# An attention and mixture layer on eight cores: fewer weight loads at the start, an expert product one chunk earlier, and a wait split by expert

**Profiler page.** How to read it: one execution, slowest core, us unless ns; L and a number is a source line. 1 busy time by engine, 2 the same in 40 slices (tenths; PEclk the granted TensorE clock), 3 DMA queues, 4 the chain that set the end, 5 groups by cost and what they waited for, 6 DMA issues and landing times.

```text
span 626.3 us, 8750 instructions; the slowest of 8 cores (614.6 to 626.3 us)
## 1 busy us (share of the span) xinstructions
PE 473.8 (76%) x2855; PEld 236.5 (38%) x2855; DVE 254.6 (41%) x645; ACT 227.4 (36%) x728; POOL 27.8 (4%) x56
## 2 busy tenths in 40 slices
PE   0659999998778776777669486595688568889984
PEld 0224444444444445656434142242343234333331
DVE  3000013334666664333214151533637771454553
ACT  0113330002656665232445273444646302233233
POOL 2011000000000000000201010010100000000000
PEclk9989999999999997796877697877989978999897
DMA  7459715005100004435299775945918100112222
GB/s 103 74 100 149 139 27 108 1 1 101 34 2 1 0 2 68 77 60 95 39 151 170 129 120 92 160 76 111 165 29 177 44 1 1 58 77 105 98 100 100
DMA packets 10716, 49.26 MB, mean 79 GB/s; under 512 B 1949, under 2 KB 3104, under 8 KB 8433
## 3 DMA queue, kind: packets, MB, share of 16 engines
q0 software_dynamic: 7152, 38.12, 36.3%
q1 hardware_dynamic: 3522, 10.60, 4.6%
HBM read 77.38 MB, written 9.45 MB: 139 GB/s over the span
## 4 chain that ended last, share of the span: by engine, by line
PE 47%; DMA 24%; DVE 11%; ACT 10%; issue 6%; POOL 1%; DVEq 0%; ACTq 0%; POOLq 0%
DMA scr<-wuaug 14%; PE pb L334 8%; PE pb L293 6%; PE pb L473 5%; PE pb L1045 5%; PE pb L368 4%; DMA xstg<-xtok 4%; DMA axA<-xT 3%; DMA wg<-wk 3%; ACT scr L404 2%; ACT scr L409 2%; PE pb L595 2%; PE pb L565 2%; PE pb L427 1%; DVE scr L547 1%
## 5 line engine op out<-in xcount | busy, mean ns | idle before, releaser
L293 PE MATMUL pb<-axA,wg 128*128 128x512 bf16 x224 | 57.3, 398 | 29.0 <-DMA axA<-xT 23.3
L404 ACT ACTIVATE scr<-pb,mxb 128x64 bf16<-128x64 f32 x128 | 42.1, 329 | 94.8 <-DVE mxb L399 94.8
L473 PE MATMUL pb<-wg,scr 128*65 128x512 bf16 x112 | 37.8, 494 | 44.7 <-DMA scr<-wuaug 37.8
L728 PE MATMUL pb<-wg,axD 128*128 128x512 bf16 x256 | 62.4, 388 | 5.8 <-DVE iostg L745 5.2
L1045 PE MATMUL pb<-wg,axC 128*128 128x512 bf16 x240 | 58.2, 386 | 8.1 <-ACT iostg L1087 8.1
L368 PE MATMUL pb<-axA,wg 128*128 128x512 bf16 x224 | 53.6, 379 | 1.1 <-DVE axC L341 1.1
L334 PE MATMUL pb<-wg,axA 128*128 128x512 bf16 x224 | 53.6, 379 | 0.0
L681 ACT ACTIVATE axD<-pb,ddbuf 128x64 bf16<-128x64 f32 x128 | 46.6, 383 | 15.1 <-DVE ddbuf L670 14.9
L687 ACT ACTIVATE axD<-pb,ddbuf 128x64 bf16<-128x64 f32 x128 | 47.2, 390 | 0.0
L298 ACT ACTIVATE axD<-pb,smallsb 128x512 bf16<-128x512 f32 x32 | 22.0, 688 | 65.5 <-PE pb L290 65.5
L293 PEld LDWEIGHTS pb<-axA,wg 128*128 128x128 bf16 x224 | 22.4, 102 | 58.8 <-issue 35.7
(11 more groups left out here) (171 smaller groups left out, 738.8 us busy)
## 6 DMA issues: line engine op xcount, KB each, us to landing
wg<-wct POOLq DMA_DIRECT2D x8, 2048.0 KB, 16.5
out<-iostg SPq DMA_DIRECT2D x16, 512.0 KB, 2.6
axA<-xT POOLq DMA_DIRECT2D x4, 1024.0 KB, 11.9
wg<-wk POOLq DMA_DIRECT2D x4, 512.0 KB, 6.2
wg<-wv POOLq DMA_DIRECT2D x1, 2048.0 KB, 27.7
wg<-wq POOLq DMA_DIRECT2D x1, 2048.0 KB, 15.0
wg<-wo POOLq DMA_DIRECT2D x1, 2048.0 KB, 16.0
xstg<-xtok POOLq DMA_DIRECT2D x8, 256.0 KB, 12.1
```

What stands on the lines that cost most here:

```text
L293: st=(kc == 0): t.matmul(o, a, b, start=st, stop=False))
L404: sc.activation(o, i_, AF.Exp, bias=b, scale=1.0))
L473: st=(kc == 0): t.matmul(o, a, b, start=st, stop=False))
L728: st=(kc == 0): t.matmul(o, a, b, start=st, stop=False))
```

**Timings so far.**

- time, median of 2 runs: 626.85 us (626.33 to 627.37)
- profiled execution, its own time: 628.98 us
- its span (slowest core, core 2): 626.3 us
- spans of the 8 cores: 614.6 to 626.3 us
- granted TensorE clock, mean by core: 0.899 to 0.904
- PE busy: 473.8 us (76%)
- DVE, ACT busy: 254.6 us (41%), 227.4 us (36%)
- chain that ended last: PE 47%, DMA 24%, DVE 11%, ACT 10%, issue 6%
- of it, DMA `scr<-wuaug` (last of the expert loads): 14%
- of it, DMA `xstg<-xtok`, `axA<-xT`, `wg<-wk`: 4%, 3%, 3%

**Computes.**

```python
q, k, v = split_heads(x@Wq.T+bq), split_heads(x@Wk.T+bk), split_heads(x@Wv.T+bv)   # 16 heads of 64
alpha = softmax over (l, f) of (k@W0 - 0.5*sum(k*k))      # W0: 64x64 per head
N, D  = alpha.T @ v, sum over l of alpha
phi   = softmax over f of (q@W0)
x     = layernorm(x + ((phi@N) / (phi@D + 1e-6)) @ Wo.T + bo)
# one of 8 experts is picked per batch element, by the moments of x
idx   = argmin_e losses(mean(x), mean(x*x), disc_mu[e], disc_sigma[e])
h     = relu(x @ down_W[idx] + down_b[idx])
y     = (h @ up_W[idx] + up_b[idx]) @ conv_W[idx].T + conv_b[idx]
out   = layernorm(x + x @ base_W.T + base_b + y)
```

**Modification.** Three edits. The key weights come in two loads of 4096 columns, not in four of 2048, and their semaphores `gxb` and `gxc` go. The second expert product is emitted after chunk 6 of the chunk loop, not after chunk 7. Each scaled identity raises the semaphore, and the first eight selection matmuls wait each for their own, where one wait for all eight stood.

```diff
-        emi("gpsimd", lambda g: g.dma_start(wg[:, 0:2048], wk[:, 0:2048]), "g1", 16)
+        emi("gpsimd", lambda g: g.dma_start(wg[:, 0:4096], wk[:, 0:4096]), "g1", 16)
         emi("gpsimd", lambda g: g.dma_start(axA[:, 0:4096], xT[:, 0:4096]), "g1", 16)
         wait("gpsimd", "g1", cnt["g1"])
-        emi("gpsimd", lambda g: g.dma_start(wg[:, 2048:4096], wk[:, 2048:4096]),
+        emi("gpsimd", lambda g: g.dma_start(wg[:, 4096:8192], wk[:, 4096:8192]),
             "gx", 16)
         wait("gpsimd", "gx", cnt["gx"])
-        emi("gpsimd", lambda g: g.dma_start(wg[:, 4096:6144], wk[:, 4096:6144]),
-            "gxb", 16)
-        wait("gpsimd", "gxb", cnt["gxb"])
-        emi("gpsimd", lambda g: g.dma_start(wg[:, 6144:8192], wk[:, 6144:8192]),
-            "gxc", 16)
-        wait("gpsimd", "gxc", cnt["gxc"])
         emi("gpsimd", lambda g: g.dma_start(axA[:, 4096:8192], xT[:, 4096:8192]),
             "xq1", 16)
...
-            if i == 2:
+            if i == 4:
                 wait("tensor", "gx", gx_all)
-            if i == 4:
-                wait("tensor", "gxb", gxb_all)
-            if i == 6:
-                wait("tensor", "gxc", gxc_all)
...
-            if c in (3, 7):
+            if c in (3, 6):
                 emit_me_next()
...
+        ve_mid_e = {}
         for e in range(E):
-            emi("vector", lambda v, e=e: v.tensor_scalar(
+            ve_mid_e[e] = emi("vector", lambda v, e=e: v.tensor_scalar(
                 mid128[:, e * 128:e * 128 + 128], identb_s[:],
-                maskbc[:, e:e + 1], None, ALU.mult),
-                "ve" if e == E - 1 else None)
+                maskbc[:, e:e + 1], None, ALU.mult), "ve")
...
         wait("tensor", "ga", gd_dw)
-        wait("tensor", "ve", ve_mid)
         wait("tensor", "sc", sc_x2_done)
         for c in range(C):
             for e in range(E):
+                if c == 0:
+                    wait("tensor", "ve", ve_mid_e[e])
```

More of the change, by code:

```diff
@@ L129, in build_program @@
         for k in ("pe", "sc", "ve", "sd", "gp", "g0", "ga", "gb",
-                  "gc", "gw", "g1", "gx", "gxb", "gxc", "xq1", "xq2", "xq3",
-                  "g2", "s0",
+                  "gc", "gw", "g1", "gx", "xq1", "xq2", "xq3", "g2", "s0",
                   "sx0", "sx1", "sx2", "sx3", "so0", "so1", "sm", "sm2", "sm3"):
@@ L135, in build_program @@
                    gc=0, gw=0, g1=0, gx=0, xq1=0, xq2=0, s0=0, sx0=0, sx1=0,
-                   so0=0, so1=0, sm=0, sm2=0, sm3=0, xq3=0, g2=0, sx2=0, sx3=0,
-                   gxb=0, gxc=0)
+                   so0=0, so1=0, sm=0, sm2=0, sm3=0, xq3=0, g2=0, sx2=0, sx3=0)
         opsq = {k: [] for k in ("tensor", "scalar", "vector", "sync", "gpsimd")}
@@ L205, in build_program @@
         gx_all = cnt["gx"]
-        gxb_all = cnt["gxb"]
-        gxc_all = cnt["gxc"]
         g2_all = cnt["g2"]
```

**Effect.** Run time went down by 2.1%.

The change makes the kernel faster by about 2.15%: the ratio to the time before is 0.9785, 95% interval 0.9746 to 0.9824, which on 627 us is 13.5 us (11.0 to 15.9). Medians of all executions are 617.0 us (12) and 627.5 us (10).

The account below looks back on a forecast made before the run. The prediction took loads standing one behind the other, not the engines, as the bound: 626.85 - 5.2 - 8.2 - 0.9 = 612.5 us, taken as 611.8 with some clock regained, range 606.5 to 617.5 us.

Parts of the forecast that it names:

- The opening: Key-weight and x loads at the start: two chained loads, not four, end at about 40.3 us, 5.2 us earlier.
- The clock in K: TensorE computing the keys: shorter gaps may spare a half-clock restart; some clock regained takes 612.5 to 611.8 us.
- The moved product: Second expert product after chunk 6: starts 8.2 us earlier without a stall, and the chain of loads behind moves as much.
- The selection: Selection matmuls behind eight DVE multiplications of 1.39 us: starting after the first saves about 0.9 us.
- The way to the other side: Tokens still wait for the 1 MB downw load behind chunk 7; half of 8.2 us lost, 616 us (within 2%: 0.25).

**Why the prediction was right, and where its sizes were off.**

The measured cause: the loads that the kernel waited for in a row were started earlier in two places, at the start, where two waits between key-weight loads went (4.7 us), and in the middle, where the third expert's weights were requested 7.9 us earlier. With the two key-weight loads alone the kernel took 0.9873 of the time before, with the moved expert product alone 0.9898, and together with the selection's waits 0.9785, 13.5 us of 627 us. The prediction named these two places, summed them and the selection to 14.3 us, took 0.7 us more for the clock and forecast 611.8 us (606.5 to 617.5). The median was 617.0 us, near the upper end of the range; the ratio puts the time at 613.4 us (626.85 times 0.9785).

**The opening: right, 5.2 us forecast, 4.7 us measured (mean of cores).** The prediction sized the first stage by its bytes, with its end at 21.6 us, and put two loads of 8.87 us behind, each issued when the one ahead has landed. On the slowest core the stage ended at 20.9 us and the two loads took 9.64 and 9.39 us, so the two errors partly cancel (41.0 us for the end, not 40.3). That what pays is the two waits less, and not the larger loads, was shown by key weights in quarters of the old size, issued in pairs behind one wait: the second x quarter landed at 39.5 us, with the change at 39.3 us, before at 43.9 us. That is 2.3 us for each wait removed (4.7 over 2). The Trainium skill, "DMA: Bandwidth & Descriptors", section "Anatomy of one DMA — SWDGE (gpsimd) path", gives a load issued by GpSimd a fixed cost of about 2.0 us beside its bytes; the traces come near it, with 2.3 us for each wait here, GpSimd's 0.5 us of issue in it.

**The clock in K: named, 0.7 us taken without a working, 1.5 to 1.8 us measured.** The prediction said that shorter gaps may spare TensorE a restart at half clock while it computes the keys (K). After a wait of 5.79 us for x the first seven matmuls took 3.15 us on one core before; with the key loads alone, after 0.35 us, they took 1.67 us on another, and the rest of K behind the second x quarter fell from 43.7 to 42.0 us in the mean of the cores (42.3 us with the whole change). The Trainium skill, "TensorE: Matmul & The Clock Gate", section "HAM oscillation — how this bites in real kernels", describes a kernel whose matmul bursts restart at half clock behind each wait for a load; the traces agree for the wait of 5.79 us, while behind that of 0.35 us the clock stayed up.

**The moved product: right in its path and, partly by luck, in its size.** The prediction let the second expert product, moved ahead of the last of the eight chunks (chunk 7), start 8.2 us earlier, found its weights there without a stall, and passed the 8.2 us through the token loads and the expert loads. Measured from the request for the second expert's weights, the third request came 7.9 us earlier in the mean of the cores (after 26.69 us, not 34.61 us), the product met no stall, and the loads behind kept the lead. Two things were not in the sum. First, the product can be slower in its new place: on the slowest cores it started 8.1 us earlier but took 6.31 us, not 4.61 us, at a granted clock of 0.68, not 1.00, so the request gained only 6.4 us there. The mean comes near 8.2 us because on half of the cores after the product kept full clock, and on two before it hadn't; that is luck. Second, the new order also saves time on TensorE, on the slowest cores 12.79 us before and 10.60 us after for product and chunk 7 together: the squares of the keys that DVE must have ready for chunk 7 are hidden behind the expert product, and chunk 7 runs its matmuls at clock 1.00, not 0.56. With the product left in its new place and the request held until chunk 7's matmuls were done, the request came 4.0 us later than in the full change and still 3.9 us earlier than before.

**The selection: 0.9 us forecast, 0.29 us measured.** This is the term that was most mis-sized. The prediction started the selection after the first of the eight DVE multiplications (1.39 us together) and took about 0.9 us as saved, without showing how. TensorE's timeline of the selection before on core 2, then after on core 0:

```profile
515.02 0.37 PE L929 MATMUL pb<-convb_s,mask 8*1 8x512 bf16 x1
516.29 3.02 PE L956 MATMUL pb<-axD,scr 128*128 128x64 bf16 x64 [0.90 <-DVE mtmp L941]
519.13 4.24 PE L972 MATMUL pb<-axB,scr 65*65 65x512 bf16 x16
523.30 1.70 PE L1014 MATMUL pb<-axC,axB 128*64 128x512 bf16 x7
```
```profile
501.23 0.37 PE L915 MATMUL pb<-convb_s,mask 8*1 8x512 bf16 x1
501.54 3.44 PE L943 MATMUL pb<-axD,scr 128*128 128x64 bf16 x64
504.78 4.52 PE L959 MATMUL pb<-axB,scr 65*65 65x512 bf16 x16
509.23 1.70 PE L1001 MATMUL pb<-axC,axB 128*64 128x512 bf16 x7
```

The selection starts 0.31 us behind the matmul ahead of it, not 1.27 us, but ends 8.00 us behind it, not 8.28 us; over the 8 cores the mean falls from 8.26 to 7.97 us. Nor was that steady: with the request held and with quarters of the old size, both of which keep the split wait, one core each took 10.4 us, with the sixteen 512-column matmuls (the third row of each list above) at half clock in 7.02 us, and the mean there was 8.3 us; with the one wait none of 24 cores took more than 8.3 us. Whether the split wait has to do with it wasn't tested. The first chunk's sum still needs the eighth identity, which DVE makes no sooner; only seven short matmuls can be hidden beneath DVE, at about 47 ns each (3.02 us over 64) 0.33 us.

**The way to the other side** that the prediction named, tokens that still wait for the down weights behind chunk 7, didn't come about. That load was issued 2.7 us after the third request, while the 2 MB of that request were still on their way, and the next token load, which waits until the first tokens have been used, was issued 27.3 us after the request, before 27.9 us (mean of cores).

**What became of the lead.** In the mean of the cores it was 16.6 us at the end of the profiled execution, 14.1 us on the slowest core and 13.5 us by the ratio. The metric is the slowest core, and the cores of the kernel after lay 16.9 us apart, before 11.7 us. Why they spread wasn't tested; with key weights in quarters of the old size they lay 9.3 us apart and the lead in the mean of the cores was 13.5 us, so it isn't steady. In the mean of the cores the sizes of the four terms, 4.7, 1.5, 7.9 and 0.3 us, add up to 14.4 us.

**What to carry to other kernels.**

Count the waits in a chain of loads, not the loads: two loads issued together behind one wait did as well as one of double size, and each wait that went was worth 2.3 us. Where one buffer is refilled over and over, look for the first point at which its reader can run without a stall; moving the reader there starts every refill behind it earlier. Look also at what the new order does to the matmuls: here it filled a gap in which TensorE had idled, and chunk 7 ran at full clock where it had run at about half, while the moved product lost some of its own. Splitting a wait in front of a sum gains only the short work that can run ahead of the last operand.

**What the runs showed of the hardware that wasn't expected.**

The same chunk of 69 matmul records took 6.07 us of TensorE time at granted clock 0.56 and 3.94 us at 1.00. Its instructions are the same; ahead of it ran chunks with idle time before each of them in the one case, and 16 matmuls of 512 columns in the other. Which of the two differences matters wasn't tested.

A wait of 2.74 us for a load was followed by half clock on one core (3.13 us for seven matmuls, 1.67 us at full), while on seven others of that execution, with shorter waits or none, the clock stayed up. But the length of the wait doesn't settle it: in other executions the clock was up after 3.00 us and down after 2.24 us.
